# Four of W_down's weight chunks multiplied by seven block products, for both pairs of output tiles, with block sums on GpSimd

**Profiler page.** One profiled execution on the slowest core, in us unless ns is written; L12 is line 12 of the kernel. 1 busy time (PEld: TensorE's weight loads), 2 busy tenths in 40 slices (PEclk: granted clock), 3 DMA queues, 4 the chain that ended last, 5 costly groups with the idle time before them and its releaser, 6 DMA issues.

```text
span 225.3 us, 3277 instructions
## 1 busy us (share of the span) xinstructions
PE 221.3 (98%) x1087; PEld 184.8 (82%) x1087; DVE 175.8 (78%) x264; ACT 116.2 (52%) x178; POOL 2.3 (1%) x6
## 2 busy tenths in 40 slices
PE   7999999999999999999999999999999999999995
PEld 3889988878888888887878888888888888889884
DVE  3789999899897989898897694306277999886873
ACT  4689797455465655656664654205232645362300
POOL 0000000000000000000000000000000300000000
PEclk9999999999999999999999999999999999999999
DMA  6993250225424323240304402496610000000045
GB/s 235 365 271 120 66 154 12 55 69 154 121 61 113 73 95 93 73 129 17 95 3 102 120 27 86 126 360 241 171 54 0 0 0 3 0 1 0 0 181 194
DMA packets 15729, 22.78 MB, mean 101 GB/s; under 512 B 2530, under 2 KB 10114, under 8 KB 15714
## 3 DMA queue, kind: packets, MB, share of 16 engines
q1 hardware_dynamic: 15712, 22.59, 31.7%
q10 hardware_dynamic: 2, 0.00, 0.0%
HBM read 20.48 MB, written 2.10 MB: 100 GB/s over the span
## 4 chain that ended last, share of the span: by engine, by line
PE 97%; DMA 1%; ACT 0%; DVE 0%; issue 0%
PE psum L1217 34%; PE psum L1166 29%; PE psum L1441 9%; PE psum L1206 5%; PE psum L1396 4%; PE psum L1319 4%; PE psum L1230 4%; PE psum L1417 3%; PE psum L1176 2%; DMA full<-first 1%; PE psum L1303 1%; PE psum L1185 1%; PE psum L1452 1%; ACT parts L606 0%; DVE full L1157 0%
## 5 line engine op out<-in xcount | busy, mean ns | idle before, releaser
L1217 PE MATMUL psum<-parts,w_hi 128*128 128x512 f32 x224 | 69.9, 393 | 0.0
L1217 PEld LDWEIGHTS psum<-parts,w_hi 128*128 128x128 f32 x224 | 39.9, 189 | 7.2 <-issue 0.5
L1217 PE MATMUL psum<-parts,w_lo 128*128 128x512 f32 x112 | 43.6, 390 | 0.0
L782 DVE TENSOR_TENSOR w_lo<-w_raw,w_hi 128x512 fp32r<-128x512 f32 (+4 forms) x42 | 21.0, 521 | 17.7 <-ACT w_hi L685 17.4
L1166 PE MATMUL psum<-parts,w_hi 128*128 128x512 f32 x128 | 34.3, 389 | 0.0
L1166 PEld LDWEIGHTS psum<-parts,w_hi 128*128 128x128 f32 x128 | 23.9, 188 | 4.9
L1217 PEld LDWEIGHTS psum<-parts,w_lo 128*128 128x128 f32 x112 | 21.0, 188 | 4.6
L782 DVE TENSOR_TENSOR parts<-full,parts 128x1024 fp32r<-128x1024 f32 (+1 forms) x21 | 20.9, 1016 | 4.3 <-ACT parts L558 2.8
L851 DVE TENSOR_TENSOR full<-psum,full 128x512 f32<-128x512 f32 x24 | 16.5, 687 | 6.0 <-ACT full L575 3.3
L1166 PE MATMUL psum<-parts,w_lo 128*128 128x512 f32 x64 | 19.7, 389 | 0.0
L1166 PE MATMUL psum<-early_act,w_hi 128*128 128x512 f32 x64 | 17.2, 391 | 0.0
(11 more groups left out here) (128 smaller groups left out, 354.6 us busy)
## 6 DMA issues: line engine op xcount, KB each, us to landing
w_raw<-w_gate_up SPq DMA_DIRECT2D x10, 512.0 KB, 3.9
b_raw<-b_gate_up SPq DMA_DIRECT2D x72, 48.0 KB, 2.0
full<-x_t SPq DMA_DIRECT2D x6, 512.0 KB, 6.9
w_raw<-w_down SPq DMA_DIRECT2D x11, 256.0 KB, 2.9
out_t<-full SPq DMA_DIRECT2D x7, 256.0 KB, 2.2
b_raw<-b_gate_up SPq DMA_DIRECT2D x8, 96.0 KB, 2.9
full<-first SPq DMA_DIRECT2D x1, 640.0 KB, 4.7
sums<-a_gate_up SPq DMA_DIRECT2D x8, 64.0 KB, 5.2
```

The lines of the kernel that those rows point to most:

```text
L782: nc.vector.tensor_tensor(out, raw, hi.bitcast(F32), ALU.subtract).then_inc(ready, 1)
L1217: mm = nc.tensor.matmul(out, w, v[k], start=first and k == 0 and w is w_h and v is v_hi, stop=closes and k == 1 and w is w_l, skip_group_c ...
```

**Starting point.**

| | before |
|---|---|
| time, median of 3 | 227.94 us |
| the profiled execution: time / span | 227.1 us / 225.3 us |
| TensorE (PE) busy | 221.3 us, 98%, 1,087 matmuls |
| VectorE (DVE) busy | 175.8 us, 78% |
| ScalarE (ACT) busy | 116.2 us, 52% |
| GpSimd (POOL) busy | 2.3 us, 1% |
| granted TensorE clock | 1.00 |
| memory moved | 22.78 MB, 101 GB/s on average |

**Reference program.**

```python
# layer 0, for each sequence b, with A_*, B_* picked by its index
gate = x @ W_gate.T + (x @ A_gate.T) @ B_gate.T * 0.5
up   = x @ W_up.T   + (x @ A_up.T)   @ B_up.T   * 0.5
act  = silu(gate) * up
x    = x + act @ W_down.T + (act @ A_down.T) @ B_down.T * 0.5
# layer 1
x    = x + x @ W.T + (x @ A_one.T) @ lora_B.T * 0.5
```

**Modification.** Of the ten full chunks, 8 and 6 (`firsts`) and 9 and 7 (`seconds`) leave the direct order. Their part of all four output tiles is computed by seven block products in the form already in the kernel: two pairs of output tiles by two token halves, two chunks deep. Differences of the activations (`act_mix`) are made by VectorE, the weight sums by GpSimd, and partial results are kept in the rows that x is loaded into. The direct order has six chunks; its ring carries only the first two output tiles (256 columns), and the columns of the other two (`low`) are loaded a second time, later. The four block sums of the last linear go from VectorE to GpSimd. There is one warm-up product more, and in two places two low parts change places. Semaphores and addresses are left out below.

```diff
...
-WARM_UP = 8
+WARM_UP = 9
...
-        order = [0] + list(range(2, FC))
+        firsts, seconds = (8, 6), (9, 7)
+        order = [0, 2, 3, 4, 5, FC - 1]
...
+        def down_loaded_block(half, rows):
+            return w_raw[:, 1 - half, :].rearrange("p (k c) -> p k c", c=H)[:, :, rows * PAIR:(rows + 1) * PAIR]
+        down_of = {A11: down_loaded_block(0, 0), A12: down_loaded_block(1, 0), A22: down_loaded_block(1, 1),
+                   S1: down_loaded_block(0, 1), S2: sums[:, 0:H].rearrange("p (k c) -> p k c", c=PAIR),
+                   S3: down_loaded_block(0, 0), S4: down_loaded_block(0, 1)}
...
+        act_mix = {T1: rows_of_firsts[:, :, 0:HALF], T3: rows_of_firsts[:, :, HALF:TOK],
+                   T2: rows_of_seconds[:, :, HALF:TOK], T4: rows_of_seconds[:, :, 0:HALF]}
...
-            sp.wait_ge(late_lo_ready, 2 * (FC - 1 - FIRST_W))
+            sp.wait_ge(late_lo_ready, 2 * (FC - FIRST_W))
             for f in range(2):
                 load_down(order[f], f)
-            sp.wait_ge(late_lo_ready, 2 * (FC - FIRST_W))
             for b in range(SEQS):
                 sp.dma_start(a_down_raw[b % 2][:, b // 2 * FC * RANK:(b // 2 + 1) * FC * RANK],
                              a_down[bass.ds(seq[b], 1), :, :].rearrange("i p n -> (i p) n")).then_inc(a_down_loaded, 16)
-            for i in range(2, FC - 1):
+            load_down_pair(0)
...
+            sp.wait_ge(a_down_lo_ready, 1)
+            load_down_pair(1)
...
+            sp.wait_ge(act_mix_lo_ready, 4)
+            for k in range(HC):
+                sp.dma_start(x_full[k], x_t[k * P:(k + 1) * P, :]).then_inc(x_again[k], 16)
+            for k in range(2, HC):
+                load_one(k)
+            label = indices(1, LABELERS)
+            sp.wait_ge(b_down_ready, 1)
+            for b in range(SEQS):
+                sp.dma_start(a_one_raw[:, b * P:(b + 1) * P],
+                             a_one[bass.ds(label[b], 1), :, :].rearrange("i p n -> (i p) n")).then_inc(a_one_loaded, 16)
+            sp.dma_start(b_one_raw, b_one).then_inc(b_one_loaded, 16)
+            sp.wait_ge(b_one_ready, 1)
+            for i in range(2):
+                load_low(order[i], i)
+            sp.wait_ge(down_block_lo_ready, len(down_order))
+            for k in range(2):
+                load_one(k)
+            for i in range(2, len(order)):
+                sp.wait_ge(low_lo_ready, i - 1)
+                load_low(order[i], i % 2)
...
+            pool.wait_ge(down_block_lo_ready, 1)
+            down_sum(down_of[S3], down_of[A11], down_loaded_block(0, 1), ALU.subtract)
+            pool.wait_ge(down_pair_loaded[1], 32)
+            pool.wait_ge(down_sum_ready, 1)
+            down_sum(down_of[S1], down_loaded_block(0, 1), down_of[A22], ALU.add)
+            pool.wait_ge(last_c21_ready, 1)
+            pool.wait_ge(up_left, FC - FIRST_W)
+            down_sum(down_of[S2], down_of[A22], down_of[S3], ALU.subtract)
+            pool.wait_ge(down_block_lo_ready, down_order.index(S1) + 1)
+            pool.wait_ge(down_sum_ready, 3)
+            down_sum(down_of[S4], down_of[A12], down_of[S2], ALU.subtract)
...
+            pool.wait_ge(one_lo_ready, 1)
+            one_sum(one_of[S3], one_of[A11], one_loaded_block(0, 1), ALU.subtract)
+            pool.wait_ge(one_sum_ready, 1)
+            one_sum(one_of[S1], one_loaded_block(0, 1), one_of[A22], ALU.add)
+            one_sum(one_of[S2], one_of[A22], one_of[S3], ALU.subtract)
+            pool.wait_ge(one_lo_ready, 2)
+            pool.wait_ge(one_sum_ready, 3)
+            one_sum(one_of[S4], one_of[A12], one_of[S2], ALU.subtract)
...
+            hi_of_next_down(2)
+            act.wait_ge(down_pair_loaded[0], 32)
+            hi_of_block(A11)
+            hi_of_late_act(8)
+            hi_of_late_act(9)
+            hi_of_next_down(3)
+            hi_of_late_act(10)
+            hi_of_act_mix(1, T1)
+            hi_of_next_down(4)
+            hi_of_act_mix(3, T2)
+            hi_of_act_mix(4, T4)
+            hi_of_next_down(5)
+            act.wait_ge(b12_done, 1)
+            hi_of_act_mix(4, T3)
+            act.wait_ge(down_pair_loaded[1], 32)
+            hi_of_block(A12)
+            act.wait_ge(down_sum_ready, 2)
+            hi_of_block(S1)
+            act.wait_ge(down_sum_ready, 3)
+            hi_of_block(S2)
...
+            act.wait_ge(down_step_done, len(order))
+            hi_of_block(S3)
...
+            act.wait_ge(down_p1_done, 1)
+            act.wait_ge(down_sum_ready, 4)
+            hi_of_block(S4)
...
+            hi_of_block(A22)
+            hi_of_low(0)
+            hi_of_low(1)
+            act.wait_ge(down_p4_done, 1)
+            for k in range(2):
+                act.wait_ge(one_loaded[k], 16)
+            hi_of_one(A11)
+            for i in range(2, len(order)):
+                act.wait_ge(low_step_done, i - 1)
+                hi_of_low(i)
+                if i == 3:
+                    act.wait_ge(one_sum_ready, 2)
+                    hi_of_one(S1)
...
+            lo_of_front(2, 0)
             lo_of_mix(2, T3)
-            lo_of_front(2, 0)
...
+            lo_of_down(2, 0)
             lo_of_a_down(0)
             lo_of_a_down(1)
-            for i in range(2, FC - 1):
-                lo_of_down(i, i % 2)
-                if i + LATE < FC:
-                    lo_of_late_act(i + LATE)
-                if i == LATE:
-                    dve.wait_ge(b_down_hi_ready, 1)
-                    lo(down_short_lo[SHORT:P], b_down_raw, down_short_hi[SHORT:P], b_down_ready)
-                if i == FC - 3:
-                    lo_of_one(A11)
-                    dve.wait_ge(one_lo_ready, 1)
-                    one_sum(one_of[S3], one_of[A11], one_loaded_block(0, 1), ALU.subtract)
-                    for k in range(2, HC):
-                        dve.wait_ge(one_loaded[k], 16)
-                    dve.wait_ge(one_sum_ready, 1)
-                    one_sum(one_of[S1], one_loaded_block(0, 1), one_of[A22], ALU.add)
-                    dve.wait_ge(b_down_ready, 1)
-                    one_sum(one_of[S2], one_of[A22], one_of[S3], ALU.subtract)
-                    lo_of_one(S1)
-                    dve.wait_ge(one_lo_ready, 2)
-                    dve.wait_ge(one_sum_ready, 3)
-                    one_sum(one_of[S4], one_of[A12], one_of[S2], ALU.subtract)
+            lo_of_block(A11)
+            lo_of_late_act(8)
+            lo_of_down(3, 1)
+            lo_of_late_act(9)
+            lo_of_late_act(10)
+            dve.wait_ge(act_lo_ready, FC)
+            act_mix_of(T1, act_mix[T3], act_mix[T1])
+            act_mix_of(T3, act_mix[T2], act_mix[T3])
+            lo_of_down(4, 0)
+            dve.wait_ge(act_mix_ready, 2)
+            act_mix_of(T2, act_mix[T2], act_mix[T1])
+            dve.wait_ge(act_mix_ready, 3)
+            act_mix_of(T4, act_mix[T4], act_mix[T2])
+            dve.wait_ge(act_mix_ready, 4)
+            lo_of_act_mix(1, T1)
+            lo_of_down(5, 1)
+            lo_of_act_mix(2, T2)
+            lo_of_act_mix(3, T4)
+            lo_of_act_mix(4, T3)
+            lo_of_block(A12)
+            lo_of_block(S1)
+            lo_of_block(S2)
...
+            def keep_in_x(rows, banks, done, ready):
+                dve.wait_ge(done, 1)
+                nc.vector.tensor_tensor(mix_full(rows), banks, mix_full(rows), ALU.add).then_inc(ready, 1)
...
+            keep_in_x(T1, down_up_banks, down_p1_done, down_p1_kept)
...
+            lo_of_block(S4)
+            keep_in_x(T3, down_up_banks, down_u2_done, down_u2_kept)
+            dve.wait_ge(a_one_hi_ready, 1)
+            lo(a_one_hl[:, :, :, 1, 0, :], a_one_loaded_columns(0), a_one_hl[:, :, :, 0, 0, :], a_one_lo_ready)
+            dve.wait_ge(down_u2_kept, 1)
+            keep_in_x(T3, down_p5_banks, down_p5_done, down_p5_kept)
+            lo_of_block(A22)
+            keep_in_x(T2, down_up_banks, down_u3_done, down_u3_kept)
+            lo_of_low(0)
+            lo_of_low(1)
+            dve.wait_ge(a_one_hi_ready, 2)
+            lo(a_one_hl[:, :, :, 1, 1, :], a_one_loaded_columns(1), a_one_hl[:, :, :, 0, 1, :], a_one_lo_ready)
+            dve.wait_ge(down_short_hi_ready, 1)
+            lo(down_short_lo[0:SHORT], down_short_loaded(), down_short_hi[0:SHORT], down_short_lo_ready)
+            lo_of_one(A11)
+            for i in range(2, len(order)):
+                lo_of_low(i)
+                if i == 3:
+                    lo_of_one(S1)
...
+            def down_product(out, b, j, v_hi, v_lo, first=False, closes=True, closed=False):
+                pe.wait_ge(down_block_lo_ready, down_order.index(b) + 1)
+                for k in range(2):
+                    cols = slice(k * PAIR + j * P, k * PAIR + (j + 1) * P)
+                    w_h, w_l = [down_block(w, b)[:, cols] for w in (w_hi, w_lo)]
+                    for w, v in ((w_h, v_hi), (w_h, v_lo), (w_l, v_hi)):
+                        mm = nc.tensor.matmul(out, w, v[k], start=first and k == 0 and w is w_h and v is v_hi,
```

(147 more changed lines are left out.)

140 lines of the change are left out of this document (80 added, 60 removed).

**Outcome.** New time over old: 1.013, so slower.

The change makes the kernel slower: 230.98 us (median of 6, 229.29 to 232.13) against 227.8 us, a ratio of 1.013 with a 95% interval of 1.0105 to 1.0155. The forecast was 226.2 us. The profiled execution took 231.38 us, with a span of 229.6 us against 225.3 us.

The account below looks back on a forecast made before the run. TensorE was taken to bound the kernel everywhere: 227.9 - 2.7 (removed products) + 1.2 (new waits) = 226.4 us, taken as 226.2 us since some queues may overlap better. Range 224.8 to 228.8 us.

Parts of the forecast that it names:

- 12 products fewer are worth 2.7 us: Chunk products on TensorE: 84 full matmuls in seven block products replace 96, at 0.227 us each, saving 2.7 us.
- VectorE has room between 130 and 160 us; TensorE waits some 0.3 us around the adapter steps: Direct steps: VectorE can absorb the added differences, splits and PSUM additions there; new TensorE waits only some 0.3 us.
- GpSimd takes 1.88 us for 512 columns; the sums are just in time: Last linear: its four block sums on GpSimd take about 7.6 us, ready just in time.
- VectorE starts adding x about 11 us before the last linear, and TensorE waits about 0.9 us there: Before the last linear: shorter covering products make VectorE reach its partial sums late; TensorE waits about 0.9 us.
- The ninth warm-up product counts nothing: Kernel start: the added warm-up product falls largely into TensorE's existing 0.3 us wait, so nothing is counted.
- The strongest way to the other side: GpSimd's sums and late loads of x and low columns come serially; TensorE waits 4 us in all: 229.2 us.

**Why the prediction was wrong.**

The prediction said 226.2 us, faster. The kernel took 230.98 us against 227.8 us. The main cause is that GpSimd's block sums and VectorE's subtractions hold each other up: VectorE lost 3.3 us beside three sums, TensorE then stood still for 2.27 us, and in most executions its clock fell behind that. With these sums on VectorE and one load moved ahead the ratio to the kernel before was 0.9995, with the load moved alone 1.0098. The prediction gave both engines their own durations, as if they ran freely side by side.

- **"12 products fewer are worth 2.7 us": right.** A stage of six products still takes 1.36 us, and the 84 block products take 19.06 us, 0.227 us each. With all block sums but one on GpSimd cut to few columns and one load moved ahead, the stretch from the first direct step to the last linear took 67.65 us against 70.30 us before: the whole 2.7 us. The kernel took 225.98 us against 227.63 us, which is 1.65 us of it; 0.9 us is paid in the last linear.
- **"VectorE has room between 130 and 160 us; TensorE waits some 0.3 us around the adapter steps": the step that failed.** TensorE waited 2.27 us there for one low part. VectorE took 1.51 us for an operation of 0.42 us and 4.54 us for two of 2.36 us, all while GpSimd summed blocks. VectorE did have the room: when it made the four sums itself, at 0.7 us each, no wait was left in the direct steps. What failed is the overlap. The prediction put down nothing for VectorE's work beside GpSimd's, and 0.3 us for a wait that measured 2.27 us. With three of those sums cut to 8 columns in all, the durations were 0.42 and 2.36 us again and the kernel took 228.27 us, ratio 1.0021 in place of 1.013: 2.5 us.
- **"GpSimd takes 1.88 us for 512 columns; the sums are just in time": too much for GpSimd, and nothing for VectorE.** The sums of the last linear took 1.3 to 1.4 us each, and nobody waited long for them. The 1.88 us was itself taken beside VectorE; after the change the same operation took 1.28 us. And the kernel before already showed the other side of it. VectorE just behind the start of that GpSimd operation at 177.11 us, and a little later:

```profile
177.86 2.27 DVE L782 TENSOR_TENSOR a_late<-b_raw,a_late 128x512 fp32r<-128x512 f32 x2
180.06 0.68 DVE L782 TENSOR_TENSOR w_lo<-b_raw,w_hi 128x512 fp32r<-128x512 f32 x1
```

  Two low parts took 2.27 us there; two of that size took 1.29 us elsewhere. What the sums of the last linear cost is on VectorE: four low parts of 128x128 took 4.06 us beside them, 1.0 us without them. The Trainium skill, "SBUF — State Buffer", section "Who interferes with whom", states that a VectorE instruction with two inputs in SBUF contends with a GpSimd instruction that reads SBUF. The Trainium skill's same page, section "SBUF: two separate sides", adds that whichever of the two starts first holds the shared ports for its whole instruction while the other blocks. The trace agrees: the slowed operations are subtractions with both inputs in SBUF, and a difference of 0.25 us took about 1 us on average beside sums of 1.3 us.
- **A cost that was not in the sum: the clock.** Behind the 2.27 us without work the granted clock fell to 0.50 for about 3.4 us and cost 1.7 us in the profiled execution. It fell in four of six executions (spans 229.1 to 230.3 us against 227.4 and 227.8 us). With eight warm-up products the profiled execution had the same wait, 2.26 us, and kept a clock of 1.00. In the four runs whose profiled wait there was 1.2 us or nothing, all 30 executions had a mean clock of 0.998 or more.
- **The queue of loads, not in the sum either.** The chunk for that step was issued at 140.97 us, behind eight adapter loads that take 6.1 us to issue. Alone this cost nothing: with the load moved ahead the time was 230.44 us, ratio 1.0098 (1.0061 to 1.0136), an interval that overlaps that of the 1.013, and the wait still 2.3 us. Once the GpSimd sums were out of the way it held TensorE 1.2 us, and moving it gave 228.27 to 227.04 us. Two causes lay one behind the other, and only the later one showed.
- **"VectorE starts adding x about 11 us before the last linear, and TensorE waits about 0.9 us there": right.** It started at 189.56 us, the last linear at 200.87 us, 11.3 us; the wait was 0.6 us, some 0.8 us by the starts of the products around it. It stayed in every run, also with GpSimd's block sums all but gone, so it is not their doing. It ended when VectorE had taken partial results out of PSUM, as predicted; that the shorter stretch before the last linear is the reason fits this, but no run varied it.
- **"The ninth warm-up product counts nothing": nothing else was shown.** With eight the kernel took 229.89 us, ratio 1.0115 (1.0068 to 1.0161), which holds the 1.013 with nine. The start of the profiled execution was 1.0 us slower than before, but starts with nine products varied by 1.3 us among themselves.

The strongest way to the other side was named as GpSimd's sums and the late loads coming one after another, with 229.2 us. The sums and a late load were the two causes, but not by that path. Nobody waited long for the sums as such, and the load that counted was that of the fifth direct chunk, not those of x or of the low columns.

With the W_down sums made by VectorE and the load moved ahead, the whole computation took 227.47 us against 227.63 us, ratio 0.9995 (0.9982 to 1.0008). So the seven-product form by itself is no loss, but in this arrangement it also wins nothing. What it removes from TensorE goes into three waits of 0.3 to 0.6 us: for the first partial result out of PSUM, for a low part beside GpSimd's sums for the last linear, and in the last linear. In its profiled execution the stretch from the first direct step (127.69 us) to the last linear (196.75 us) took 69.06 us, 1.24 us less than before, and the last linear 0.9 us more. The start took 0.4 us more, which is within what starts vary by.

**What to carry to other kernels.**

Work moved from VectorE to GpSimd is not free for VectorE: for subtractions and sums with both inputs in SBUF, count GpSimd's time on VectorE too wherever both are busy, and move such work only into stretches where VectorE idles. When TensorE is at 98%, look for the one operand in the new order whose producer now stands behind added work, and price a wait like the one of 2.27 us here with the slow clock behind it, as a cost that some executions pay (1.7 us here) and others do not. When a wait has two causes in series, taking away one alone may show nothing or half (here nothing for the load, 2.5 us for the sums, 4.0 us for both); take both away in one run before calling the rest.

**What the runs showed of the hardware that was not expected.**

- Short GpSimd operations are held up too: a sum of 8 columns took 1.12 us beside VectorE's subtractions and 0.20 us where VectorE idled. Timeline of GpSimd, the run with all sums cut but one:

```profile
134.98 1.12 POOL L560 TENSOR_TENSOR w_raw<-w_raw 128x8 f32<-128x8 f32 x1 [134.04 <-DVE w_lo L941]
...
175.28 0.20 POOL L563 TENSOR_TENSOR w_raw<-w_raw 128x8 f32<-128x8 f32 x1 [10.11 <-DVE w_lo L941]
```

- An addition that reads PSUM and SBUF was not held up by GpSimd, nor GpSimd by it: they overlapped for 0.8 us, and both took their usual 1.22 and 1.28 us. The subtraction right behind it, with both inputs in SBUF, took 1.09 us in place of 0.69 us. Timeline of VectorE, then of GpSimd, after the change:

```profile
167.44 1.22 DVE L1217 TENSOR_TENSOR full<-psum,full 128x1024 f32<-128x1024 f32 x1
168.58 1.09 DVE L936 TENSOR_TENSOR a_late<-b_raw,a_late 128x512 fp32r<-128x512 f32 x1
```

```profile
167.84 1.28 POOL L575 TENSOR_TENSOR a_late<-b_raw,a_late 32x512 fp32r<-32x512 f32 x1 [11.97 <-ACT a_late L882]
```

- A fall of the granted clock to 0.50 after one gap of 2.27 us, in a kernel that is otherwise dense, and only in some executions of the same program (four of six after the change, two of four with the load moved alone, one of four with eight warm-up products, where the profiled one kept 1.00 through a gap of 2.26 us).
- The first real products after the warm-up took 0.70 to 1.19 us for two, from one execution to the next, so a comparison of two profiles at their start carries about 1 us of chance.
